# A fused transformer-like block on eight cores: the order in which the first inputs are loaded

### Which function is being tuned?

```python
kv_c = x @ W_kv                                  # (.., 32)
kv_c = kv_c * rsqrt(mean(kv_c * kv_c) + EPS) * g_kv
q_c = x @ W_q                                    # (.., 64)
k_content, v, q_content = heads(kv_c @ W_kdec), heads(kv_c @ W_vdec), heads(q_c @ W_qdec)   # 16 heads of 8
k_rope, q_rope = heads(x @ W_krope), heads(q_c @ W_qrope)                                   # 16 heads of 32
q_rope, k_rope = rope(q_rope, cos, sin), rope(k_rope, cos, sin)
q, k = concat([q_content, q_rope]), concat([k_content, k_rope])
scores = causal(einsum('bhqd,bhkd->bhqk', q, k) * scale)
out = softmax(scores) @ v -> (..) @ W_o
```

### What does the change do?

Both blocks of x are issued first on the SyncE queue, then the first half of the rope tables; the second half still waits for the rope weights. The pick matrix, formerly the first DMA of GpSimd, waits for the rope weights, and the rows of flags (four DMAs) wait for the second half of the tables; both are now separate jobs in GpSimd's list. The copies of content rows, one job before (groups 3, 2, 1, 0), become eight jobs of three DMAs in the order of groups 0, 2, 3, 1, each waiting for its own product alone. All lists are ordered anew, and the products have other banks. The operations themselves are the same. The lists below are cut to their first lines.

```diff
 PE_TABLE = """
-turn:pro0@4 kv:0@5 qT:0@3 raw:0@4 raw:1@0 raw:2@7 kvT:0@2 raw:3@4 turn:pro1@5 v:0@6 content:0:1@0 restack:0:0@3 restack:0:1@2 restack:0:2@1
-restack:0:3@7 content:0:0@2 raw:8@6 raw:4@5 restack:1:0@4 kv:1@7 restack:1:1@3 restack:1:2@0 restack:1:3@1 restack:2:0@7 restack:2:1@6 restack:2:2@2
-restack:2:3@4 raw:5@0 raw:9@3 restack:3:0@7 restack:3:1@4 restack:3:2@5 restack:3:3@6 raw:6@0 raw:10@2 piece:0@6 piece:1@1 raw:7@3 piece:2@7 piece:3@1
...
+turn:pro0@5 kv:0@4 qT:0@2 raw:0@6 raw:1@5 raw:2@0 kvT:0@6 raw:3@3 content:0:1@2 content:0:0@6 restack:0:0@0 restack:0:1@1 restack:0:2@7 turn:pro1@0
+v:0@2 restack:0:3@1 raw:8@4 raw:4@0 restack:1:0@5 kv:1@1 restack:1:1@7 raw:5@6 restack:1:2@5 restack:1:3@1 restack:2:0@7 restack:2:1@3 restack:2:2@5
+restack:2:3@4 restack:3:0@4 restack:3:1@2 restack:3:2@3 raw:9@0 restack:3:3@7 raw:6@1 raw:10@7 piece:0@5 piece:1@2 piece:2@4 qT:1@3 raw:7@5 piece:3@2
...
 ACT_TABLE = """
-turned:pro0 qT_copy:0 swap:0 swap:1 kvT_copy:0 swap:2 high:0 turned:pro1 v_copy:0 content_high:0:1 stacked:0:0 stacked:0:1 high:1 swap:3
-content_high:0:0 swap:8 stacked:0:2 high:2 high:3 stacked:1:0 stacked:1:1 stacked:1:2 swap:4 stacked:2:0 high:8 swap:5 stacked:2:1 stacked:2:2
...
+turned:pro0 qT_copy:0 swap:0 swap:1 swap:2 kvT_copy:0 high:0 content_high:0:1 content_high:0:0 stacked:0:0 stacked:0:1 stacked:0:2 turned:pro1 high:1
+swap:3 high:2 swap:8 stacked:1:0 stacked:1:1 stacked:1:2 swap:4 stacked:2:0 high:3 stacked:2:1 v_copy:0 high:8 stacked:2:2 swap:5 swap:9 stacked:3:0
...
 DVE_TABLE = """
-ln:pro0 ln_apply:pro0 kv_mean:0 kv_scale:0 ln:pro1 rotate:0 ln_apply:pro1 rotate:1 low:0 rotate:2 stacked:0:3 low:1 rotate:3 content_low:0:1
-content_low:0:0 rotate:8 low:2 kv_mean:1 low:3 rotate:4 stacked:2:3 kv_scale:1 low:8 rotate:5 stacked:1:3 stacked:3:3 rotate:9 piece:0 piece:1 low:4
...
+ln:pro0 ln_apply:pro0 kv_mean:0 kv_scale:0 ln:pro1 rotate:0 rotate:2 ln_apply:pro1 low:0 content_low:0:1 rotate:1 content_low:0:0 low:1 stacked:0:3
+rotate:3 low:2 rotate:8 kv_mean:1 rotate:4 stacked:2:3 low:3 stacked:1:3 rotate:5 stacked:3:3 low:8 rotate:9 piece:0 piece:1 piece:2 low:4 low:5
...
 POOL_TABLE = """
-flag_rows ln:pro0 kv_mean:0 ln:pro1 rotate:0 rotate:1 rotate:2 rotate:3 rotate:8 kv_mean:1 rotate:4 fill:8 rotate:5 rotate:9 rotate:6 rotate:10
-rotate:7 fill:9 fill:10 rotate:11 rotate:12 fill:11 rotate:13 rotate:14 fill:12 fill:13 rotate:15 fill:14 fill:15 ln:ffn1_0 scales ln:rwkv_0
-mix_weights ln:ffn1_1 ln:rwkv_1 scan:1 ratio:1 ln:ffn2_1 ln:ffn1_2 ln:rwkv_2 scan:2 ratio:2 ln:ffn2_2
+ln:pro0 kv_mean:0 picks ln:pro1 rotate:0 rows rotate:1 rotate:2 rotate:3 rotate:8 kv_mean:1 rotate:4 rotate:5 fill:8 rotate:9 rotate:6 rotate:10
+rotate:7 fill:9 rotate:11 fill:10 rotate:12 rotate:13 fill:11 fill:12 fill:13 rotate:14 rotate:15 fill:14 fill:15 ln:ffn1_0 scales mix_weights
+ln:rwkv_0 ln:ffn1_1 ln:rwkv_1 scan:1 ratio:1 ln:ffn2_1 ln:ffn1_2 ln:rwkv_2 scan:2 ratio:2 ln:ffn2_2
 """
 SP_TABLE = """
-content_fill split:0 split:1 split:2 split:3 split:4 split:5 split:6 split:7 split:8 split:9 ternary_load late_load split:10 split:11 split:12
-split:13 split:14 split:15 store:1 store:2
+content_fill:0:0 content_fill:0:1 content_fill:2:0 content_fill:2:1 content_fill:3:0 content_fill:3:1 content_fill:1:0 content_fill:1:1 split:0
+split:1 split:2 split:3 split:4 split:5 split:6 split:7 split:8 ternary_load split:9 late_load split:10 split:11 split:12 split:13 split:14 split:15
+store:1 store:2
 """
 
 
@@ -1210,12 +1211,16 @@
                 pool.wait_ge(num_ready, u)
                 nc.gpsimd.tensor_tensor(num, num, er, ALU.mult).then_inc(gated, 1)
 
-            def flag_rows():
-                pool.dma_start(pick, head_picks.bitcast(F32R)).then_inc(picks_in, 16)
+            def rows():
+                pool.wait_ge(table_in[1], 16)
                 for half in range(2):
                     pool.dma_start(k_stack[half][FLAG_ROW:NROW, :, :], k_rows[:, half].bitcast(F32R)).then_inc(rows_in, 16)
                     row = q_stack[half][FLAG_ROW:FLAG_ROW + 1, :, :]
                     pool.dma_start(row, q_row[:, half].bitcast(F32R)).then_inc(rows_in, 16)
+
+            def picks():
+                pool.wait_ge(early_rope_in, 16)
+                pool.dma_start(pick, head_picks.bitcast(F32R)).then_inc(picks_in, 16)
 
             nc.gpsimd.memset(ones[:], 1.0).then_inc(pool_set, 1)
             nc.gpsimd.memset(half_neg[:], -0.5).then_inc(pool_set, 1)
@@ -1225,8 +1230,10 @@
             for kind, *at in POOL_ORDER:
                 if kind == "ln":
                     power(*at)
-                elif kind == "flag_rows":
-                    flag_rows()
+                elif kind == "picks":
+                    picks()
+                elif kind == "rows":
+                    rows()
                 elif kind == "kv_mean":
                     kv_root(*at)
                 elif kind == "rotate":
@@ -1244,14 +1251,11 @@
 
         @block.sync
         def _(sp):
-            def content_fill():
-
-                for x_ in range(2):
-                    read(sp, "content", 0, x_)
-                for g in GROUPS:
-                    for x_ in range(2):
-                        for rows, part in content_rows(0, g, x_):
-                            sp.dma_start(rows, part).then_inc(cont_in[g], 16)
+            def content_fill(g, x_):
+
+                read(sp, "content", 0, x_)
+                for rows, part in content_rows(0, g, x_):
+                    sp.dma_start(rows, part).then_inc(cont_in[g], 16)
 
             def maximum(s):
                 c, g = STAGES[s]
@@ -1277,11 +1281,10 @@
                 sp.dma_start(out[:, start - HB:start - HB + n, :], xs[:, start:start + n, :]).then_inc(stored, 16)
 
             for k in range(2):
-                if k == 1:
-                    sp.wait_ge(early_rope_in, 16)
                 sp.dma_start(xs[:, k * HB:(k + 1) * HB, :], x[:, k * HB:(k + 1) * HB, :]).then_inc(x_in[k], 16)
-                cols = slice(k * H, (k + 1) * H)
-                sp.dma_start(table[:, :, cols], rope_table[:, :, cols]).then_inc(table_in[k], 16)
+            sp.dma_start(table[:, :, 0:H], rope_table[:, :, 0:H]).then_inc(table_in[0], 16)
+            sp.wait_ge(early_rope_in, 16)
+            sp.dma_start(table[:, :, H:T], rope_table[:, :, H:T]).then_inc(table_in[1], 16)
             for kind, *at in SP_ORDER:
                 if kind == "content_fill":
                     content_fill(*at)
```

More of the change, by code:

```diff
@@ L94 @@
[L94 to L109, removed]
@@ L134 @@
-hidden:2:2:2@0 hidden:2:2:3@6 ffn_out:2:2
+turn:pro0@5 kv:0@4 qT:0@2 raw:0@6 raw:1@5 raw:2@0 kvT:0@6 raw:3@3 content:0:1@2 content:0:0@6 restack:0:0@0 restack:0:1@1 restack:0:2@7 turn:pro1@0
+v:0@2 restack:0:3@1 raw:8@4 raw:4@0 restack:1:0@5 kv:1@1 restack:1:1@7 raw:5@6 restack:1:2@5 restack:1:3@1 restack:2:0@7 restack:2:1@3 restack:2:2@5
+restack:2:3@4 restack:3:0@4 restack:3:1@2 restack:3:2@3 raw:9@0 restack:3:3@7 raw:6@1 raw:10@7 piece:0@5 piece:1@2 piece:2@4 qT:1@3 raw:7@5 piece:3@2
+piece:4@4 kvT:1@6 restack:4:0@2 restack:4:1@0 piece:5@1 piece:6@7 piece:7@6 restack:4:2@4 restack:4:3@7 v:1@3 piece:8@0 piece:9@1 piece:10@2
@@ new lines @@
+restack:5:0@6 restack:5:1@4 piece:11@2 raw:11@0 piece:12@1 piece:13@5 piece:14@3 piece:15@2 piece:16@7 maximum:0@1 raw:12@6 restack:5:2@3 maximum:1@2
+raw:13@1 piece:17@0 restack:5:3@2 restack:6:0@3 restack:6:1@7 restack:6:2@5 restack:6:3@4 piece:18@0 piece:19@7 piece:20@3 piece:21@2 piece:22@0
+step:0@5 piece:23@7 restack:7:0@3 restack:7:1@2 restack:7:2@7 maximum:2@3 restack:7:3@6 piece:24@3 piece:25@2 step:1@0 piece:26@5 piece:27@3
+content:1:1@7 piece:28@2 piece:29@5 piece:30@6 step:2@4 step:3@0 step:4@5 piece:31@3 piece:32@4 values:0@0 values:1 piece:33@3 piece:34@2 piece:35@0
@@ new lines @@
+raw:14@7 piece:36@3 piece:37@1 piece:38@2 piece:39@6 maximum:3@4 step:5@0 content:1:0@3 step:6@1 step:7@2 step:8@0 step:9@1 maximum:4@6 step:10@4
+out:0@2 raw:15@7 piece:40@5 piece:41@1 values:2@0 values:3 values:4@6 step:11@4 piece:42@0 step:12@5 piece:43@1 step:13@3 piece:44@4 piece:45@2
+step:14@0 step:15@1 out:1@5 piece:46@3 step:16@0 piece:47@4 values:5 values:6@1 piece:48@2 piece:49@3 step:17@4 step:18@5 step:19@0 maximum:5@6
+step:20@2 step:21@3 out:2@4 piece:50@5 piece:51@6 values:7 step:22@4 piece:52@5 piece:53@2 piece:54@3 step:23@1 out:3@0 piece:55@6 values:8@2 values:9
@@ new lines @@
+values:10 values:11 piece:56@6 step:24@5 piece:57@7 maximum:6@2 step:25@1 step:26@3 step:27@4 step:28@5 piece:58@7 piece:59@1 step:29@2 heads:0@6
+piece:60@0 piece:61@7 piece:62@3 step:30@4 step:31@1 piece:63@5 piece:64@0 out:4@4 values:12@3 values:13 values:14 values:15 maximum:7@2 piece:65@6
+piece:66@0 piece:67@1 step:32@5 step:33@4 step:34@3 step:35@7 step:36@2 piece:68@5 step:37@6 step:38@4 piece:69@3 piece:70@0 step:39@1 out:5@7
+piece:71@2 piece:72@3 piece:73@5 piece:74@6 piece:75@0 step:40@4 values:16@7 values:17 piece:76@3 step:41@2 step:42@5 step:43@6 piece:77@4 piece:78@1
@@ new lines @@
```

(91 more changed lines are left out.)

39 lines of the change are left out of this document (removed).

### What does the profiler show before the change?

One profiled execution on the slowest core, in us unless ns is written; L12 is line 12 of the kernel. 1 busy time (PEld: TensorE's weight loads), 2 busy tenths in 40 slices (PEclk: granted clock), 3 DMA queues, 4 the chain that ended last, 5 costly groups with the idle time before them and its releaser, 6 DMA issues. The chain is left out here.

```text
span 280.3 us, 5058 instructions; the slowest of 8 cores (274.1 to 280.3 us)
## 1 busy us (share of the span) xinstructions
PE 236.8 (84%) x1652; PEld 162.2 (58%) x1652; DVE 197.8 (71%) x592; ACT 161.9 (58%) x325; POOL 106.0 (38%) x124
## 2 busy tenths in 40 slices
PE   0753798969898898499999999999999999775986
PEld 0420564526545575367876767686766858454675
DVE  4305569899999797499997993778776976422451
ACT  2160399978756555255763664794878579531533
POOL 7104858999548469003407920500101003110220
PEclk9996599999999999999999999999999999957679
DMA  6990004956936969901930000000000000000001
GB/s 134 212 84 22 0 7 88 126 104 112 130 61 98 125 99 123 127 6 43 127 128 5 0 0 4 2 4 0 3 0 4 0 5 0 4 0 0 0 0 40
DMA packets 6633, 14.18 MB, mean 51 GB/s; under 512 B 1706, under 2 KB 2602, under 8 KB 6602
## 3 DMA queue, kind: packets, MB, share of 16 engines
q0 software_dynamic: 3344, 8.43, 22.4%
q1 hardware_dynamic: 2688, 4.40, 8.3%
q10 hardware_dynamic: 576, 1.03, 1.5%
HBM read 4.02 MB, written 0.26 MB: 15 GB/s over the span
## 5 line engine op out<-in xcount | busy, mean ns | idle before, releaser
L796 ACT ACTIVATE probs<-shared 128x512 f32<-128x512 f32 (+1 forms) x160 | 77.4, 564 | 41.7 <-PE shared L588 21.1
L977 DVE CUSTOM_DVE_ANT_0 shared<-shared,future_strip 128x128 f32<-128x128 f32 (+3 forms) x128 | 61.0, 503 | 5.3 <-PE shared L542 4.9
L542 PE MATMUL shared<-k,q 121*128 121x512 f32 (+2 forms) x192 | 60.2, 398 | 1.5 <-DVE mx L977 1.2
L564 PE MATMUL shared<-q,k 123*128 123x256 f32 x320 | 56.6, 302 | 5.2 <-DMA q<-m_parts 4.9
L564 PEld LDWEIGHTS shared<-q,k 123*128 123x128 f32 x320 | 47.1, 191 | 12.5 <-DMA q<-m_parts 6.4
L980 DVE TENSOR_REDUCE mx<-shared 128x1 f32<-128x512 f32 x64 | 43.9, 687 | 6.4 <-PE shared L542 6.2
L542 PEld LDWEIGHTS shared<-k,q 121*128 121x128 f32 x192 | 32.3, 190 | 15.4 <-issue 7.0
L1137 POOL TENSOR_TENSOR rstd<-var_eps,half_neg 128x2 f32<-128x2 f32 (+1 forms) x10 | 8.4, 835 | 85.0 <-DVE var_eps L905 85.0
L588 PE MATMUL shared<-probs,v_all 128*32 128x256 f32 (+1 forms) x640 | 38.9, 363 | 0.6 <-ACT probs L796 0.3
L588 PEld LDWEIGHTS shared<-probs,v_all 128*32 128x32 f32 x640 | 16.8, 109 | 17.8 <-issue 5.6
L521 PE MATMUL shared<-rope,pick 128*96 128x512 f32 x64 | 19.9, 441 | 3.1 <-DVE mx L977 1.4
(11 more groups left out here) (154 smaller groups left out, 382.4 us busy)
## 6 DMA issues: line engine op xcount, KB each, us to landing
q<-rope POOLq DMA_DIRECT2D x12, 256.0 KB, 6.5
k<-rope POOLq DMA_DIRECT2D x6, 256.0 KB, 6.5
k<-probs POOLq DMA_DIRECT2D x6, 256.0 KB, 7.8
table<-rope_table SPq DMA_DIRECT2D x2, 512.0 KB, 12.0
q<-cont SPq DMA_DIRECT2D x12, 64.0 KB
k<-cont SPq DMA_DIRECT2D x12, 64.0 KB
q<-cont POOLq DMA_DIRECT2D x12, 64.0 KB, 7.4
k<-cont POOLq DMA_DIRECT2D x12, 64.0 KB, 7.4
```

What stands on the lines that cost most here:

```text
L542: give(nc.tensor.matmul(ps[:, 0:wide], q_stack[i // HB][0:FLAG_ROW + 1, HG * g + h, i % HB * P:(i % HB + 1) * P], k_stack[kh][0:FLAG_ROW + ...
L564: ins = nc.tensor.matmul(ps[:, hh * Q:(hh + 1) * Q], k_stack[j // HB][0:NROW, h, j % HB * P:(j % HB + 1) * P], q_stack[c * Q // H][0:NROW, ...
L796: freed(nc.scalar.activation(dst, src, ACT.Exp, scale=SCALE), "step", n)
L977: ins = nc.vector.tensor_tensor_reduce(ps, ps, future_strip[:, H - width:H], 1.0, NEVER, ALU.add, ALU.max, accum_out=dst)
```

### How fast was the old version?

| | before |
|---|---|
| time, median of 3 runs | 282.79 us (281.89 to 283.16) |
| the profiled execution's own time | 282.36 us |
| its span on the slowest core (0) | 280.3 us |
| spans of the eight cores | 274.1 to 280.3 us |
| TensorE busy | 236.8 us, 84% |
| VectorE busy | 197.8 us, 71% |
| ScalarE busy | 161.9 us, 58% |
| GpSimd busy | 106.0 us, 38% |
| granted TensorE clock, mean of core 0 | 0.939 |
| VectorE waiting for the input before its statistics | 11.1 us in 2 waits |

### What did the forecast say?

The prediction took the kernel to be bound, where the change acts, by the late load of x's second block. It summed 282.8 - 8 - 1 + 1 = 274.8 us and predicted 275.0 us, range 270.5 to 280.0.

### What happened to the run time?

Change in run time: -4.3%.

The changed kernel took 270.56 us (269.50 to 270.94, 4 runs) beside 282.34 us of the kernel before (281.79 to 283.16, 4 runs). The ratio is 0.9574, with a 95% interval of 0.9535 to 0.9614: 4.3% faster, about 12 us.

What follows compares the result with a forecast made beforehand.

Steps and rivals of the forecast that it cites:

- VectorE's 9.12 us wait for the second block would go: Ahead of VectorE's layer norm of the second block: statistics can begin near 14.5 us instead of 23.55, 9 us off.
- the first rotate start about 8 us earlier: At the first rotate, which then waits for swapped halves at about 17 us and the tables: 8 us of 9 taken.
- x standing first on the queue: In the loads: x issued first puts both blocks in SBUF by about 8 to 10 us, so statistics begin 9 us earlier.
- The prediction allowed the tables "1 or 2 us": At the first rotate: the tables, now behind x, come an estimated 1 or 2 us later than before.
- pick matrix and rows merely lose an early place they can spare: In GpSimd's loads: both lose early places but have until the first restack and the first scores; no gain was counted.
- The clock, taken as 1 us: The granted clock stays high or recovers sooner, adding an estimated 1 us of gain.
- The new lists, taken as a loss of 1 us: In the later stages, to the end: lists that fit differently take 1 us from the gain.
- First scores at 40 to 42 us, held by the copies of group 3: At the first scores: group 3 copied as fifth and sixth job, yet scores start near 40 to 42 instead of 50.24.
- The forecast wait of GpSimd for the second tables: In GpSimd's list between two rotates: it stands for the second tables, an estimated 1 to 2 us.
- 8 + 1 - 1 = 8 us: Whole kernel: 8 us from the earlier rotate, 1 us from the clock, less 1 us for lists that fit differently.
- the term for the loads: At the head of the kernel: moving x first gains 8 us of the 9 us wait.

### Why was the prediction partly right and where it failed?

**That VectorE's 9.12 us wait for the second block would go, and the first rotate start about 8 us earlier: right as an event.** The wait is gone (statistics at 14.40 instead of 23.55 us) and the first rotate of the median core went from 24.1 to 16.7 us, 7.4 us.

**That this comes from x standing first on the queue: wrong, and this is the step that failed.** With x first alone the kernel took 278.38 us, 3.2 us less than before by the ratio: the block came, but the first half of the tables, issued behind it, landed 21.6 us after its issue, at 23.2 us instead of 12.1, and the rotate waited for it instead. The prediction allowed the tables "1 or 2 us". With x left in its old place and pick matrix and flag rows deferred the kernel took 272.24 us, and with the flag rows alone deferred 271.65 us. The main cause of the measured gain is therefore that the four loads of flag rows, two of 96 KB into three partitions and two of 32 KB into one, no longer run beside x, the weights and the tables: ratio 0.9634 for that alone, where the whole change has 0.9574. The second block had been slow since the packets of its queue took 0.34 us each instead of 0.11, and not chiefly since it was issued at 11.35 us; 11.73 us was nearly early enough once the rows were gone (1.12 us of wait instead of 9.12). Once pick matrix and rows are deferred, no gain of x first is seen: 272.13 us with it (ratio 0.9648, interval 0.9611 to 0.9685) and 272.24 without (0.9670, 0.9644 to 0.9696).

**That pick matrix and rows merely lose an early place they can spare: wrong in sign for the rows.** Giving up their early place was read as a small cost; it brought nearly the whole gain of the loads. The pick matrix alone deferred gave 280.81 us, ratio 0.9938. The profile before had held the hint: 32 KB of flag row took 11.6 to 18.6 us to land, and in 12 to 20 us the DMA engines' busy share was near 1 while they moved 89 GB/s.

**The clock, taken as 1 us: too small.** Under the same old lists the time from first rotate to first scores was 24.0 to 25.3 us on the cores of before, on the slowest of them with a granted clock of 0.50, the 1.2 GHz level, from 24 to 36 us, after TensorE's idle 7.91 us; with pick matrix and rows deferred it was 21.7 us on every core, on the slowest of them at 1.00. That is 2.3 to 3.6 us, and the first scores of these lists came 9.5 us earlier with all loads changed. How much of the 2.3 to 3.6 us is the clock's is not isolated. Seven added matmuls in the idle stretch of the kernel before give a bound: the one core whose clock then stayed at 1.00 needed 22.7 us for the stretch, its neighbours 24.0 to 25.2, which is 1.3 to 2.5 us. They lifted the mean granted clock from 0.948 to 0.959 but not the time (ratio 1.0005), since the slowest core's clock fell all the same.

**The new lists, taken as a loss of 1 us: wrong in sign.** With the loads of before they give about 4.8 us (276.99 us, ratio 0.9829). On top of the new loads, 0.9574 against 0.9648, it is about 2 us, with intervals that meet at their ends (0.9535 to 0.9614 and 0.9611 to 0.9685). The windows show where. TensorE's busy time is the first number behind the length of a window. All loads changed, old lists, slowest core (7):

```profile
80.00:100.00 20.00, 17.50 (x151) 12.34 (x149) 16.67 (x54) 11.74 (x26) 13.47 (x23) 1.00 0.95 111
100.00:120.00 20.00, 16.09 (x134) 11.51 (x133) 14.06 (x50) 8.75 (x20) 1.85 (x4) 0.91 0.51 58
120.00:140.00 20.00, 19.61 (x183) 14.76 (x181) 18.73 (x69) 11.45 (x26) 6.25 (x11) 1.00 0.62 103
```

The changed kernel, slowest core (5):

```profile
80.00:100.00 20.00, 19.79 (x175) 13.77 (x174) 18.67 (x64) 13.25 (x30) 11.15 (x19) 1.00 0.86 115
100.00:120.00 20.00, 19.16 (x192) 14.33 (x191) 18.41 (x62) 12.23 (x28) 11.15 (x17) 1.00 0.73 90
120.00:140.00 20.00, 16.97 (x148) 13.61 (x147) 15.97 (x61) 10.92 (x23) 5.57 (x8) 0.91 0.69 94
```

TensorE is busy for 55.92 of the 60 us instead of 53.20: the new lists gain 5.36 us from 80 to 120 us and lose 2.64 behind it. The eight cores agree: 55.7 to 58.3 us beside 53.1 to 54.2. Their last copy job of the second half is issued at 117 to 122 us on the eight cores, under the old lists at 125 to 126. Which line of the lists does it was not tried.

**First scores at 40 to 42 us, held by the copies of group 3: late by a little.** The content copies went out from 25.7 us, as forecast, and the scores came at 41.9 to 45.1 us. Copying group 3 first moved them to 40.0 to 43.4 and the time to 270.29 us, within the noise; the old lists with the new loads had them at 38.7 us and were still about 2 us slower at the end. So between these lists an early start of the scores is not what decides the end. The forecast wait of GpSimd for the second tables did not come: the first row load went out at 19.73 us, right behind the first rotate.

**The sum.** 8 + 1 - 1 = 8 us was forecast and 12 came. The shift of the loads with its clock was worth about 10 instead of 9, and the lists gave 2 instead of taking 1, which is most of the difference. That the term for the loads came near its size is luck: x first, the reason given for it, was worth 3.2 us alone, and the rows, whose deferral was put at nothing, carried nearly all of it. The time, 270.56 us, lay at the very edge of the range that began at 270.5.

### What carries over to other kernels?

When a load is late, ask what else is in flight beside it before moving it forward, and compare bytes moved with the DMA engines' busy share: here a share near 1 at 89 GB/s was the sign of a few long packets among many short ones, and the packet sizes of the window showed them. Here the loads into one and three partitions belonged behind the wide ones that the first stage waits for, and moving one load at a time told which mattered. A wait that disappears from one load can reappear at the next in the same list, so cost the next arrival by a measured landing, not by its bytes.

### What did the runs show of the hardware?

The four narrow loads are 256 KB; beside them the packets of SyncE's queue took 0.34 us on average instead of 0.11. In the kernel before, the 96 KB loads among them went as six packets of 32 KB, each 3.6 to 6.0 us long and up to three in flight at a time from 10.78 to 22.32 us; 2 KB packets of SyncE's queue that started meanwhile took 0.37 us at the median, the others 0.08. The pick matrix, 288 KB over 128 partitions on the same queue, did next to no harm: with it early and the rows late the second block landed 3.2 us after its issue, where it took 12.2 before. So it is the form of the loads and not their bytes or their queue. The 32 KB packets are the likely part of that form, as the 32 KB loads went in 2 KB packets; but the two kinds of row load were not moved apart, nor was the cut into packets changed.

The Trainium skill, on its page DMA: Bandwidth & Descriptors, section Queues, rings and completion order, says that a DMA engine takes turns between the queues it has work for, packet by packet. The 0.34 and 0.11 us agree with loads of two queues getting in each other's way. So does the kernel with the pick matrix alone deferred, in which the last 5 KB packets of the rope weights started at 14.87 and 14.99 us, after 32 KB packets had ended at 14.66 and 14.77 us; the trace does not say which engine a packet was on, so the turns themselves are not shown. The section Back-pressure in remote DMA of the same page of the Trainium skill says, of copies between cores, "Stalled writes stall the source SDMA engine's other queues too." These loads are local; the trace shows slower packets of the other queue, and not whether a stalled write is the reason.

The slowest core decides: after the change the spans of the eight cores reach from 260.2 to 269.1 us, and over its four runs the longer span goes with the lower granted clock (0.956 at 269.1, 0.987 at 260.5). Before they reached from 274.1 to 280.3.
